# Two attention layers on one core: in the drain of layer 1, four casts change engine and two sums change place, and each row's maximum and exponent bias are issued earlier

### What does this kernel compute?

```
def layer0(x, inp, adj, w):                 # x, inp: 6144 x 128, adj: 6144 x 6144 int32
    scores = where(adj > 0, x @ w @ inp.T, -2**32 + 1)
    return softmax(scores / 0.07, axis=1) @ inp

def layer1(x, adj, W, a1, a2):
    Wh = x @ W
    e = leaky_relu((Wh @ a1)[:, None] + (Wh @ a2)[None, :], 0.2)
    att = softmax(where(adj > 0, e, -9e15), axis=1)
    return elu(att @ Wh)

x = layernorm(x + layer0(x, inp, adj, w))
x = layernorm(x + layer1(x, adj, W, a1, a2))
```

### Which lines change?

In pass 48 alone, the four casts to `moved_hi` are issued by VectorE in place of ScalarE. The sums of tile 45, which ScalarE made at step 4 of pass 48, and of tile 46, which it made at step 4 of pass 49, are now at steps 3 and 5 of pass 49. In every pass that makes scores, VectorE issues `row_max` and `exp_bias` at the last step ahead of that step's low part and of the layer norm's statistics, where they were behind both.

```diff
@@ ScalarE, tile_steps
-                    if 0 <= c - LAG < MOVED and 1 <= t <= NB:
+                    if 0 <= c - LAG < MOVED and 1 <= t < NB:
                         i = c - LAG
                         act.wait_ge(exp_set, C * (t - 1) + i + 1)
...
-                    if c == 4 and t >= 3:
+                    if c == 4 and 3 <= t < NB:
                         score_sums(t - 3)
+                    if t == NB + 1 and c in (3, 5):
+                        score_sums(NB - 3 + (c - 3) // 2)
@@ VectorE, tile_steps, behind the masked maximum of a pair
+                    if c == C - 1 and scores_of(known):
+                        dve.wait_ge(masked, PAIRS * (t + 1))
+                        nc.vector.reduce_max(row_max[:], part_max[:], AX_X).then_inc(max_set, 1)
+                        dve.wait_ge(max_set, t + 1)
+                        after(dve, exp_set, C * (t - 1) if known is None or known >= 2 else 0)
+                        nc.vector.tensor_scalar(exp_bias[:, par:par + 1], row_max[:], -EXP_SCALE, PROB_SHIFT, ALU.mult,
+                                                ALU.add).then_inc(bias_set, 1)
+                    if t == NB and 0 <= c - LAG < MOVED:
+                        i = c - LAG
+                        dve.wait_ge(exp_set, C * (NB - 1) + i + 1)
+                        dve.wait_ge(movedT_in[t % 2], movedT_loads(t - 2))
+                        nc.vector.tensor_copy(moved_hi[:, i * CHUNK:(i + 1) * CHUNK], row_chunk(1 - par, i)).then_inc(moved_hi_set, 1)
                     if turn_at(known, c):
...
@@ VectorE, tile_steps, at the end of the step
-                    if c == C - 1 and scores_of(known):
-                        dve.wait_ge(masked, PAIRS * (t + 1))
-                        nc.vector.reduce_max(row_max[:], part_max[:], AX_X).then_inc(max_set, 1)
-                        dve.wait_ge(max_set, t + 1)
-                        after(dve, exp_set, C * (t - 1) if known is None or known >= 2 else 0)
-                        nc.vector.tensor_scalar(exp_bias[:, par:par + 1], row_max[:], -EXP_SCALE, PROB_SHIFT, ALU.mult,
-                                                ALU.add).then_inc(bias_set, 1)
```

### Where does the old version spend its time?

One profiled execution on the slowest core, in us unless ns is written; L12 is line 12 of the kernel. 1 busy time (PEld: TensorE's weight loads), 2 busy tenths in 40 slices (PEclk: granted clock), 3 DMA queues, 4 the chain that ended last, 5 costly groups with the idle time before them and its releaser, 6 DMA issues.

```text
span 1452.1 us, 28336 instructions
## 1 busy us (share of the span) xinstructions
PE 1414.8 (97%) x9663; PEld 1012.1 (70%) x9663; DVE 1257.9 (87%) x2136; ACT 1069.5 (74%) x2433; POOL 1212.2 (83%) x899
## 2 busy tenths in 40 slices
PE   8899999999999999999999999979999999999995
PEld 4577777777777777777777777765666666666664
DVE  6999999999999899999999999849898898979794
ACT  6788888888888888888888888868655555545453
POOL 6788888888888888888888878738999999999995
PEclk9999999999999999999999999998999999999998
DMA  8999999999999999999999998663534343434320
GB/s 263 290 269 265 266 262 258 262 270 273 270 271 258 265 259 259 274 270 271 273 257 264 260 256 266 188 138 72 103 66 110 79 102 87 102 70 110 74 58 14
DMA packets 427918, 291.38 MB, mean 201 GB/s; under 512 B 356864, under 2 KB 403200, under 8 KB 427776
## 3 DMA queue, kind: packets, MB, share of 16 engines
q1 hardware_dynamic: 427776, 289.59, 73.0%
HBM read 160.56 MB, written 40.89 MB: 139 GB/s over the span
## 4 chain that ended last, share of the span: by engine, by line
PE 95%; DVE 3%; issue 1%; ACT 1%; DMA 0%; POOL 0%; ACTq 0%; DVEq 0%; SPq 0%; POOLq 0%
PE ps L622 17%; PE ps L708 13%; PE ps L701 12%; PE ps L648 11%; PE ps L624 9%; PE ps L661 8%; PE ps L660 8%; PE ps L659 8%; PE ps L685 6%; PE ps L592 1%; PE ps L719 1%; DVE rows L974 1%; DVE neg_mask L949 1%; PE ps L585 0%; DVE pT_lo L983 0%
## 5 line engine op out<-in xcount | busy, mean ns | idle before, releaser
L833 ACT ACTIVATE rows<-rows,exp_bias 128x512 f32<-128x512 f32 x576 | 417.6, 725 | 57.0 <-DVE exp_bias L1033 57.0
L533 POOL TENSOR_TENSOR p_lo<-p,p_hi 128x1024 fp32r<-128x1024 f32 x180 | 423.7, 2392 | 23.1 <-ACT p_hi L869 11.9
L974 DVE CUSTOM_DVE_ANT_0 rows<-ps,neg_mask 128x1024 f32<-128x1024 f32 x288 | 352.1, 1222 | 79.9 <-PE ps L661 72.5
L1068 DVE SCALAR_TENSOR_TENSOR p<-ps,e_col,edgesT 128x1024 f32<-128x1024 f32 x288 | 349.7, 1275 | 53.2 <-PE ps L678 36.7
L440 POOL TENSOR_SCALAR edges<-neg_mask 128x1536 uint8<-128x1536 bf16 x190 | 307.4, 1618 | 97.0 <-DVE neg_mask L949 85.1
L869 ACT CAST p_hi<-p 128x1024 fp32r<-128x1024 f32 x180 | 185.1, 1047 | 167.7 <-DVE p L1068 165.1
L622 PE MATMUL ps<-vals,pT_hi 128*128 128x256 f16 x1536 | 296.2, 274 | 1.4 <-ACT att L812 0.9
L819 ACT CAST pT_hi<-ps 128x512 f16<-128x512 f32 x384 | 222.8, 580 | 92.1 <-PE ps L648 91.9
L482 POOL TENSOR_TENSOR inp_sb<-rows,inp_sb 128x512 f16<-128x512 f32 x192 | 281.5, 1486 | 9.6 <-ACT inp_sb L827 1.9
L624 PE MATMUL ps<-vals,pT_lo 128*128 128x128 f16 x1536 | 275.6, 220 | 0.0
L983 DVE TENSOR_TENSOR pT_lo<-ps,pT_hi 128x512 f16<-128x512 f32 x384 | 250.7, 683 | 12.5 <-ACT pT_hi L819 12.5
(11 more groups left out here) (119 smaller groups left out, 1857.1 us busy)
## 6 DMA issues: line engine op xcount, KB each, us to landing
adj_sb<-adj SPq DMA_DIRECT2D x192, 768.0 KB, 5.4
edge_rows<-edges SPq DMA_DIRECT2D x192, 192.0 KB, 4.8
xq<-x SPq DMA_DIRECT2D x48, 64.0 KB, 2.9
xr<-x SPq DMA_DIRECT2D x48, 64.0 KB, 5.5
out<-y_w SPq DMA_DIRECT2D x5, 512.0 KB, 3.5
inp_sb<-inp SPq DMA_DIRECT2D x3, 768.0 KB, 8.2
inp_sb<-inp_sb SPq DMA_TRANSPOSE x96, 4.6
edgesT<-edge_rows SPq DMA_TRANSPOSE x48, 5.5
```

The costliest lines, as they stand in the source:

```text
L533: nc.gpsimd.tensor_tensor(p1_lo[:, m % LO_SLOTS, :], p1[:, (NB * g + n) % P_SLOTS, :], p1_hi[:, m % HI_SLOTS, :].bitcast(F32), ALU.subtrac ...
L833: nc.scalar.activation(row_chunk(1 - par, c), row_chunk(1 - par, c), ACT.Exp, bias=exp_bias[:, 1 - par:2 - par], scale=EXP_SCALE, accum_ou ...
L974: nc.vector.tensor_tensor_reduce(row_pair(par, k), scores_pair(k), neg_mask_row[:, 2 * k * CHUNK:2 * (k + 1) * CHUNK], 1.0, -3.0e38, ALU.a ...
L1068: nc.vector.scalar_tensor_tensor(out=p1[:, (NB * g + n) % P_SLOTS, :], in0=ps[:, R_ROW:R_ROW + 2, :].rearrange("p b w -> p (b w)"), scalar ...
```

### How fast was the old version?

| what | before |
|---|---|
| median of 3 runs | 1453.31 us |
| lowest to highest | 1448.89 to 1453.78 us |
| profiled execution, own time | 1454.16 us |
| profiled execution, span | 1452.1 us |
| granted TensorE clock, mean of the span | 0.99 |
| TensorE busy | 1414.8 us, 97% |
| VectorE busy | 1257.9 us, 87% |
| GpSimd busy | 1212.2 us, 83% |
| ScalarE busy | 1069.5 us, 74% |

### Faster or slower?

Slower: a run takes 0.6% more time than it did.

The change made the kernel slower: 1460.56 us against 1452.01 us (medians of 6 runs each), ratio 1.006 with a 95% interval of 1.0047 to 1.0073. The prediction had said 1450.2 us. The kernel before takes either 1448.9 to 1451.7 us (12 of its 32 executions on record) or 1453.1 to 1454.6 us (20 of them), so its median depends on the set: beside the experiments it was 1453.44 us, and against that the change costs 7.1 us.

The account below looks back on a forecast made before the run. TensorE was taken to bound the steady stretch and ScalarE's list the first drain stretch; 2.6 us for casts and sums, 0.2 for the bias and 0.4 for the clock, 3.2 us off 1453.31, gave 1450.2 us, range 1446.5 to 1453.4.

Parts of the forecast that it names:

- the steady stretch: Middle tiles: TensorE works 799.69 of 800.00 us, so gains of VectorE or ScalarE there are not in the sum.
- the strongest way to be slower: All 48 tiles: maximum and bias ahead of the low part stall TensorE's transposes, 16 us; slower by over 0.5%: chance 0.03.
- a step of slack there: In the tiles: low parts have a step to spare, so the stall of TensorE's transposes was doubted.
- The drain's list: First drain stretch: ScalarE's exponentials, casts and sums set the time; four casts off and two sums moved give 2.6 us.
- The 0.60 us for the sums: First drain stretch: two sums at 0.30 us each, moved behind the last exponential, give back 0.60 us.
- its term: Drain: bias some 0.9 us earlier gives only 0.2 us, as the next cast on ScalarE comes hardly sooner.
- The clock term: Second drain stretch, granted clock 0.89: shorter TensorE idle time ahead may keep it up; 0.4 us, between nothing and about 1.3.

### Why was the prediction wrong?

**The main cause: a delay of 0.38 us in every tile, on a path with 0.07 to 0.08 us to spare.** `row_max` and `exp_bias`, issued ahead of the low part, made it start 0.38 us later at the end of every tile, and TensorE stood still for about 0.31 us of that. The path is this: TensorE turns a chunk of weights into one of two banks, VectorE takes the float16 low part (`pT_lo`) out of it, and only then may TensorE turn another chunk into that bank. The prediction put the steady stretch, where TensorE never rests, at nothing. It named as the strongest way to be slower that maximum and bias, ahead of the low part, stall TensorE's transposes in all 48 tiles, and doubted this because "a tile's low parts have a step of slack there". That step of the argument failed. The two banks do give each transpose a whole step of 1.75 us. But VectorE uses that step up: it goes through its list in order, and at the last step of a tile a masked maximum of 1.23 us, which waits for the scores of that same step, stands ahead of the low part. In the kernel before, the low part of one step ends at 502.55 us, and the weight load of the transposes of two steps on begins at 502.74 us; 0.12 us of the 0.19 go to the signal.

With maximum and bias moved alone the kernel lost 12.1 us (1465.56 against 1453.44 us), and a tile took 19.68 us for 19.37. With only the maximum ahead of the low part, which delays it by 0.20 us, a tile took 0.12 us longer; with both, 0.38 us of delay, 0.31 us longer; with the statistics ahead and the bias left last, 1.00 us of delay, 0.92 us longer. With both moved to just behind the low part a tile took as long as before. Over 47 tiles 0.312 us are 14.7 us; in the profiles the first tiles (2.4 us), the drain (4.4 us) and layer 2 (1.2 us) gave back 8.1 us of them.

The Trainium skill says, in "TensorE: Matmul & The Clock Gate", section "Architectural detail: the array is 16× 32×32, not 1× 128×128", that the queues of ScalarE and VectorE are strictly first in, first out. The traces agree: in all these kernels the low part started behind everything issued ahead of it, even behind statistics that waited 0.30 us for GpSimd while the low part's own input had been ready for over 2 us. The Trainium skill, "Perfetto Trace Analysis", section "Optimization Strategy", says that the same gap repeating on the engine that should be saturated can mean too few buffers. Here the gap of 0.33 us, 40 times in 800 us, is one for a bank; that a third bank would remove it was not tried.

**The price of that way was about right, in part by luck; its chance was not.** The prediction put it at 16 us, less 3 us from the drain, 1466 us. It took 0.34 us per tile, the time from the start of the maximum to the end of the bias, where the low part came 0.38 us later, and took nothing off for slack, where there were 0.07 us: the two errors nearly cancel. Measured were 14.7 us in the tiles and a total of 1460.56 us. A loss of over 0.5% had a chance of 3%. At the end of the last tile the trace of the kernel before shows TensorE waiting for just this low part, which had started at 947.56 us and taken 0.68 us:

```profile
948.36 0.42 PEld L648 LDWEIGHTS ps<-ident,rows 128*128 128x128 f32 x4 [0.59 <-issue]
948.39 0.63 PE L648 MATMUL ps<-ident,rows 128*128 128x128 f32 x4 [0.39 <-DVE pT_lo L983]
```

TensorE had no scores to make there and came early. In the other tiles it comes just late enough not to wait, which the 799.69 of 800.00 busy us hide: where an engine never rests, everything just ahead of it may be just in time.

**The drain's list was right in its sum.** The four casts off ScalarE's list and the sums moved out of it were to give 2.6 us. With them alone, the way from the last masked maximum to ScalarE's read of the accumulated product in pass 48 (`att`) fell from 13.67 to 11.01 us, by 2.66 us, and the kernel ran in 1448.61 us against 1453.44. The 0.60 us for the sums came out right by luck: the prediction counted 0.30 us for each of two tiles, but tile 46's sums stood behind the last exponential already (969.04 us against 965.22), and tile 45's are two instructions, at 954.68 and 954.97 us, of 0.30 us each.

**The bias gave 0.4 us in the drain, twice its term, and its gain at the start was missed.** In the whole change the same way took 10.61 us, 0.4 us less than with casts and sums alone, for 0.2 us forecast. The prediction treated the bias as a matter of steady tiles and drain. In the first tile it stood behind a mask of 2.12 us, and with the bias put only just behind the low part, where it delays nothing, the kernel ran in 1449.99 us, 3.5 us less than before.

**The clock term came out larger, and why is open.** The prediction gave 0.4 us, at most some 1.3 us, for a shorter idle time of TensorE ahead of the drain's second stretch. In the profile of the kernel before, the way from one `att` to the next took 12.85 us, with a stretch at a granted clock of 0.66, that is, for a part of it at the lower level of 1.2 GHz:

```profile
961.00:966.00 5.00, 5.00 (x40) 4.44 (x38) 2.03 (x4) 3.29 (x10) 0.52 (x2) 0.66 0.99 176
```

After the change it took 11.30 us at 1.00. The same split runs through all eight profiles. The three kernels' profiles with the bias last and the casts in place (before, and the two with the statistics ahead) have a stretch at 0.64 to 0.68 and took 12.85 to 12.97 us; the five with the casts moved, the bias earlier, or both have 1.00 there and took 11.30 or 11.31 us. So either part of the change went with these 1.55 us. That a shorter idle time is the reason is not shown: in the 6 us ahead of it TensorE was busy for 3.41 us before and for 3.39 us with maximum and bias moved alone, which kept 1.00. As the kernel before also has executions of 1448.9 to 1451.7 us, none of which left a profile, it may not always have that stretch.

The 1.24 us of layer 2 come with the casts and the sums: from its first product of weights layer 2 took 470.8 us in the two kernels that have them moved, and 472.1 to 472.2 us in the one before and the three with the bias moved without them. The clock comes back earlier in the two: from 23 to 30 us behind the `att` of pass 48 the granted clock was 0.90 and 0.96 in them and 0.62 to 0.71 in the four. Why was not tested. The sum itself, 1453.31 less 3.2 us, gives 1450.1 us, where the prediction has 1450.2.

### What carries over to other kernels?

When one engine is busy all the time, ask of each operation moved to an earlier place in another engine's list what it is put ahead of, and read from the timeline how long before its use that one's result is ready; the slack of a ring of buffers, counted in steps, may already be used up by a long operation in the same list. An operation of 0.15 us is not small when it is repeated in 47 tiles and the path has 0.07 to 0.08 us to spare. What is meant for the first and last tiles should be done in those tiles alone, where its gain is: here everything won lay at the two ends, and everything lost in the middle. A kernel with the four casts and the sums moved, and the bias just behind the low part, was not run.

### What did the runs show of the hardware that was not expected?

VectorE's cast of 128x512 from float32 to float16 took 0.42 us by itself, in the kernel with only the casts and the sums moved, and 1.32 us beside GpSimd's subtractions. VectorE in the drain of the kernel after:

```profile
964.11 0.43 DVE L992 CAST inp_sb<-rows 128x512 f16<-128x512 f32 x1
...
964.73 1.67 DVE L992 CAST inp_sb<-rows 128x512 f16<-128x512 f32 x2
...
966.38 1.32 DVE L992 CAST inp_sb<-rows 128x512 f16<-128x512 f32 x1
```

and GpSimd in the same time:

```profile
964.62 1.16 POOL L482 TENSOR_TENSOR inp_sb<-rows,inp_sb 128x512 f16<-128x512 f32 x1 [0.36 <-DVE inp_sb L992]
966.14 3.69 POOL L482 TENSOR_TENSOR inp_sb<-rows,inp_sb 128x512 f16<-128x512 f32 x3 [0.36 <-DVE inp_sb L992]
```

The first cast met only the last 0.15 us of an addition of GpSimd's and took 0.43 us; the last one began 0.24 us behind the start of a row of three subtractions and took 1.32 us. With only the casts and the sums moved, GpSimd was idle for the whole of the first cast, which took 0.42 us, and the last one took 1.32 us again. The Trainium skill, "SBUF — State Buffer", section "SBUF: two separate sides", says that VectorE and GpSimd share a pair of ports that one of them holds for a whole instruction in some forms, while the other waits. The rows of the later casts fit that, though the first was not lengthened by the addition; no run here took GpSimd's part away to show it. It cost little: VectorE had time in the drain, and 0.51 us per cast were gone from ScalarE's list, which mattered.
